# Graph attention plus relational layer: the sort columns' one-hot sums split between the attention loop and the second layer's loop

**Profiler page.** One profiled execution on the slowest core, in us unless ns is written; L12 is line 12 of the kernel. 1 busy time (PEld: TensorE's weight loads), 2 busy tenths in 40 slices (PEclk: granted clock), 3 DMA queues, 4 the chain that ended last, 5 costly groups with the idle time before them and its releaser, 6 DMA issues.

```text
span 1203.6 us, 14594 instructions
## 1 busy us (share of the span) xinstructions
PE 913.2 (76%) x4181; PEld 658.0 (55%) x4181; DVE 767.8 (64%) x2006; ACT 411.1 (34%) x787; POOL 807.6 (67%) x852
## 2 busy tenths in 40 slices
PE   7976799999999999999995656556566565555552
PEld 6633577777777777777764434334344343343431
DVE  6656798888988888888873444444444444444434
ACT  3900476776767767677674000000000000000000
POOL 2166677777777777777701777777777777777770
PEclk9957899999999999999998777886876868878765
DMA  5434565565655656555412333333333333333355
GB/s 180 140 116 119 164 197 181 163 215 158 203 174 170 204 163 212 163 183 183 144 75 88 105 105 105 105 105 104 105 105 105 105 105 105 104 106 105 104 95 130
DMA packets 60902, 165.43 MB, mean 137 GB/s; under 512 B 15270, under 2 KB 27654, under 8 KB 57608
## 3 DMA queue, kind: packets, MB, share of 16 engines
q0 software_dynamic: 40528, 112.46, 33.7%
q1 hardware_dynamic: 19720, 51.95, 12.1%
q10 hardware_dynamic: 592, 0.26, 0.1%
HBM read 131.70 MB, written 33.30 MB: 137 GB/s over the span
## 4 chain that ended last, share of the span: by engine, by line
PE 48%; POOL 31%; issue 12%; DMA 4%; DVE 2%; ACT 1%; DVEq 0%; POOLq 0%; SPq 0%; ACTq 0%
POOL G L419 30%; PE bank L1191 15%; PE bank L1211 14%; PE bank L1104 12%; PE bank L1252 2%; DMA G<-xt_table,idx 2%; POOL G L408 1%; DMA rows<-lof_rows 1%; PE bank L1178 1%; PE bank L1036 1%; PE bank L1201 1%; ACT Hs L895 0%; PE bank L1072 0%; DMA e_dst<-in_dst_dram 0%; PE bank L1093 0%
## 5 line engine op out<-in xcount | busy, mean ns | idle before, releaser
L419 POOL DMA_INDIRECT G<-xt_table,idx x416 | 394.0, 947 | 180.3 <-issue 123.5
L408 POOL DMA_INDIRECT G<-z_table,idx x416 | 400.6, 963 | 138.8 <-issue 128.8
L1252 PE MATMUL bank<-G,scratch 128*128 128x256 f32 x832 | 303.8, 529 | 233.0 <-DMA G<-xt_table,idx 229.1
L1252 PEld LDWEIGHTS bank<-G,scratch 128*128 128x128 f32 x832 | 207.9, 261 | 328.6 <-issue 213.0
L873 DVE TENSOR_TENSOR U<-U,bank 128x256 f32 x416 | 175.1, 421 | 293.6 <-PE bank L1252 273.7
L895 ACT ACTIVATE Hs<-step,nphi 125x417 f16<-125x417 f16 x400 | 220.5, 632 | 0.0
L537 DVE TENSOR_SCALAR Ls<-iota,plo,dig 125x128 f16<-125x128 f16 x800 | 187.5, 330 | 39.1 <-PE bank L1104 39.1
L1191 PE MATMUL bank<-G,scratch 128*128 128x260 f32 x832 | 193.5, 389 | 13.8 <-DVE G L803 13.8
L1191 PEld LDWEIGHTS bank<-G,scratch 128*128 128x128 f32 x832 | 158.1, 193 | 42.8 <-issue 17.7
L1211 PE MATMUL bank<-U,hT 128*128 128x256 f32 x800 | 176.9, 379 | 0.5 <-ACT hT L986 0.5
L1104 PE MATMUL bank<-Hs,Ls 125*128 125x417 f16 x800 | 159.6, 341 | 7.2 <-DVE Ls L537 6.5
(11 more groups left out here) (200 smaller groups left out, 416.1 us busy)
## 6 DMA issues: line engine op xcount, KB each, us to landing
xt_table<-U SPq DMA_DIRECT2D x25, 1024.0 KB, 5.2
rows<-lof_rows SPq DMA_DIRECT2D x22, 544.0 KB, 7.1
G<-z_table,idx POOLq DMA_INDIRECT x416
G<-xt_table,idx POOLq DMA_INDIRECT x416, 2.7
z_table<-U SPq DMA_DIRECT2D x25, 132.0 KB, 1.7
xs<-in_x_dram SPq DMA_DIRECT2D x4, 768.0 KB, 10.7
out_dram<-xs SPq DMA_DIRECT2D x4, 640.0 KB
U<-in_L_gnn_weight_dram SPq DMA_DIRECT2D x2, 1024.0 KB, 7.6
```

Source lines behind the costliest of these rows:

```text
L408: pool.indirect_dma_start(G[:, b % 2 * T + k, :], None, z_table, bass.IndirectOffsetOnAxis(ap=idx0[:, q:q + 1], axis=0),).then_inc(s_g[b % ...
L419: pool.indirect_dma_start(G[:, t % (RB * K), 0:D], None, xt_table, bass.IndirectOffsetOnAxis(ap=idx1[:, t:t + 1], axis=0),).then_inc(s_g1[ ...
L1252: T_.matmul(bank[k % AB][:, 0:D], O[:, s * K + k, :], G[:, s * K + k, 0:D], start=True, stop=True).then_inc(s_agg1, 1)
```

**Starting point.**

- median of three: 1206.23 us
- the profiled execution, time and span: 1205.41 us, 1203.6 us
- mean granted clock of TensorE: 0.86
- TensorE busy: 913.2 us (76%)
- VectorE busy: 767.8 us (64%)
- ScalarE busy: 411.1 us (34%)
- GpSimd busy: 807.6 us (67%)

**Computes.**

```python
h = relu(layernorm(x))
x = x + layer0(h, W, attn, src, dst)      # per head: softmax over the edges of a target, sum of z[src]
h = relu(layernorm(x))
# layer 1, edge_index = stack([src, dst])
row, col = edge_index
xt = einsum('ni,rio->rno', h, weight)
messages = xt[edge_type, col]
out = segment_sum(messages, row, num_segments=3125)
x = x + relu(out + bias)
```

**Patch.** The sort's columns are cut in two kinds. The first 208 columns still sum over all tile limits (now 418, with the limit at tile 224 held twice). The last 192 columns sum only the first 225 limits in the attention loop, which yields the first 224 sorted tiles. The other 193 limits of those 192 columns are summed in the first 192 steps of the second layer's loop: at each step VectorE makes the column's `Ls` once more, ScalarE a short `Hs`, and TensorE two short matmuls. Then the later 192 tiles are worked out, and GpSimd waits for them ahead of gather 224. In the attention loop the columns begin at bucket 2, not 1, so they are spread over 23 buckets and not 24; 6 ranks run within bucket 0 and 6 within bucket 1. The load of the second layer's weights waits for an earlier event.

```diff
 S = 10
+S2 = 8
+NA = 224
+LATE = 192
+LAG = 4
 RANK_BANKS = (4, 2, 3)
-RANKS_AHEAD = 13
+RANK_CUTS = (13, 19, NB)
...
-    return (0, 0) if b == 0 else ((b - 1) * EC // (NB - 1), b * EC // (NB - 1))
+    return (0, 0) if b < 2 else ((b - 2) * EC // (NB - 2), (b - 1) * EC // (NB - 2))
...
-        step16 = sb("step16", [P, NT + 1], f16)
+        step16 = sb("step16", [P, NT + 2], f16)
...
-        U = sb("U", [P, 4 * R * D])
+        U = sb("U", [P, 2 * R * D + NB * EC // 2])
...
+        def steps_of(w, t):
+
+            return NA + 1 if w == 1 and t >= EC - LATE else NT + 2
...
-                    sp.wait_ge(s_placed, 1)
+                    sp.wait_ge(s_sdm, 1)
...
-            pool.wait_ge(s_sorted1, 1)
+            pool.wait_ge(s_sorted1[0], 1)
             pool.wait_ge(s_xtout[0], 16 * (NB // 2 + 1))
             pool.wait_ge(s_xtout[1], 16 * (NB // 2))
             for t in range(NT):
+                if t == NA:
+                    pool.wait_ge(s_sorted1[1], 1)
                 if t >= RB * K and t % K == 0:
                     pool.wait_ge(s_agg1, t - (RB - 1) * K)
...
+            def take_sums(banks, at, link):
+
                 for g in range(2):
-                    link(V.tensor_copy(srt[:, g, :], bank[banks + g][:, 0:NT + 1]))
+                    link(V.tensor_copy(srt[:, g, at], bank[banks + g][:, at]))
+
+            def add_sums(banks, at, link):
+
                 for g in range(2):
-                    link(V.tensor_tensor(srt[:, g, 0:NT], srt[:, g, 1:NT + 1], srt[:, g, 0:NT], ALU.subtract))
-
-                link(V.tensor_scalar(srt[:, 1, 0:NT], srt[:, 1, 0:NT], 0.5, None, ALU.mult))
-                link(V.tensor_scalar(ti[:, 0:NT], srt[:, 1, 0:NT], -1.0, 0.0, ALU.add, ALU.max))
-                link(V.tensor_scalar(srt[:, 1, 0:NT], srt[:, 1, 0:NT], 0.0, NO_NODE, ALU.is_equal, ALU.mult))
-                link(V.tensor_scalar(tj[:, :], ti[:, 0:NT], P - 1, None, ALU.bitwise_and))
-                V.tensor_tensor(lof1[:, 0:NT], srt[:, 1, 0:NT], tj[:, :], ALU.add)
-                link(V.tensor_scalar(ti[:, 0:NT], ti[:, 0:NT], 7, None, ALU.logical_shift_right))
-                link(V.scalar_tensor_tensor(idx1[:, :], srt[:, 0, 0:NT], 8.0, ti[:, 0:NT], ALU.mult, ALU.add))
+                    link(V.tensor_tensor(srt[:, g, at], srt[:, g, at], bank[banks + g][:, at], ALU.add))
+
+            def sorted_tiles(t0, t1, c0, link):
+
+                n, at = t1 - t0, slice(c0, c0 + t1 - t0)
+                out_at = slice(t0, t1)
+                for g in range(2):
+                    link(V.tensor_tensor(srt[:, g, at], srt[:, g, c0 + 1:c0 + n + 1], srt[:, g, at], ALU.subtract))
+
+                link(V.tensor_scalar(srt[:, 1, at], srt[:, 1, at], 0.5, None, ALU.mult))
+                link(V.tensor_scalar(ti[:, 0:n], srt[:, 1, at], -1.0, 0.0, ALU.add, ALU.max))
+                link(V.tensor_scalar(srt[:, 1, at], srt[:, 1, at], 0.0, NO_NODE, ALU.is_equal, ALU.mult))
+                link(V.tensor_scalar(tj[:, 0:n], ti[:, 0:n], P - 1, None, ALU.bitwise_and))
+                V.tensor_tensor(lof1[:, out_at], srt[:, 1, at], tj[:, 0:n], ALU.add)
+                link(V.tensor_scalar(ti[:, 0:n], ti[:, 0:n], 7, None, ALU.logical_shift_right))
+                link(V.scalar_tensor_tensor(idx1[:, out_at], srt[:, 0, at], 8.0, ti[:, 0:n], ALU.mult, ALU.add))
+
+            EARLY, LATER = (0, NA, 0), (NA, NT, NA + 1)
...
-            ranks(1, 0, RANKS_AHEAD)
+            ranks(1, 0, RANK_CUTS[0])
 
             def logits(b):
             for b in range(NB):
                 c0, c1 = columns_of(b)
                 logits(b)
-                if b >= 1:
+                if b >= 2:
                     columns(c0, c0 + 4)
                 if b + 1 < NB:
                     bucket_onehot(b + 1)
                 if b + 2 < NB:
                     bucket_turned(b + 2)
                 messages(b)
-                if b == 0:
-                    ranks(1, RANKS_AHEAD, NB)
+                if b >= 1:
+                    second_norm(b - 1)
+                if b < 2:
+                    ranks(1, RANK_CUTS[b], RANK_CUTS[b + 1])
+                else:
+                    columns(c0 + 4, c1)
+                if b == 1:
                     places(1, own)
                     V.sem_inc(s_placed, 1)
-                else:
-                    second_norm(b - 1)
-                    columns(c0 + 4, c1)
                 finish_bucket(b)
             second_norm(NB - 1)
-            sorted_tiles(1, 6, own)
-            V.sem_inc(s_sorted1, 1)
+            dve.wait_ge(s_srt[1], 1)
+            take_sums(6, slice(0, NT + 2), own)
+            sorted_tiles(*EARLY, own)
+            V.sem_inc(s_sorted1[0], 1)
 
             V.sem_inc(s_acc1, AB)
                 dve.load(regs, bt[1][0:1, ds(t0, K)])
                 return [dve.snap(r, donate=True, min_val=0, max_val=NB - 1) for r in regs]
 
+            def late_column(c, slot):
+
+                dve.wait_ge(s_hotu[1], c + (EC - S2 + 1))
+                for g in range(2):
+                    V.tensor_scalar(Ls[:, slot, g, :], iota16[0:EP, 0:P], plo[1][:, ds(c + (EC - LATE), 1)],
+                                    dig[1][:, g, ds(c + (EC - LATE), 1)], ALU.is_equal, ALU.mult).then_inc(s_L[1], 1)
+
+            def batch(name, first, i, s, late):
+
+                t0 = i * RB * K + (first + s * K)
+                at = (s + 2) % RB * K
+                onehots(iota_ps, lof1, t0 + 2 * K, O[:, at:at + K, :], K).then_inc(s_O1, 1)
+                buckets_of = load_buckets(f"{name}{s}", t0)
+                for k in range(K):
+                    b = buckets_of[k]
+                    dve.wait_ge(s_agg1, t0 + (k + 1))
+                    dve.wait_ge(s_acc1, t0 + (k + AB))
+                    r = acc1[:, ds(b, 1), :].rearrange("p b d -> p (b d)")
+                    V.tensor_tensor(r, r, bank[k % AB][:, 0:D], ALU.add).then_inc(s_acc1, 1)
+                    if late:
+                        late_column(t0 + (k + LAG), (k + LAG) % S2)
+
             dve.wait_ge(s_acc1z, 2)
-            with dve.Fori(0, NBATCH // RB) as i:
+            for c in range(LAG):
+                late_column(c, c)
+            with dve.Fori(0, LATE // (RB * K)) as i:
                 for s in range(RB):
-                    t0 = i * RB * K + s * K
-                    at = (s + 2) % RB * K
-                    onehots(iota_ps, lof1, t0 + 2 * K, O[:, at:at + K, :], K).then_inc(s_O1, 1)
-                    buckets_of = load_buckets(f"dve1{s}", t0)
-                    for k in range(K):
-                        b = buckets_of[k]
-                        dve.wait_ge(s_agg1, t0 + (k + 1))
-                        dve.wait_ge(s_acc1, t0 + (k + AB))
-                        r = acc1[:, ds(b, 1), :].rearrange("p b d -> p (b d)")
-                        V.tensor_tensor(r, r, bank[k % AB][:, 0:D], ALU.add).then_inc(s_acc1, 1)
+                    batch("early", 0, i, s, True)
+            dve.wait_ge(s_srt_late, 1)
+            add_sums(6, slice(NA + 1, NT + 2), own)
+            sorted_tiles(*LATER, own)
+            V.sem_inc(s_sorted1[1], 1)
+            with dve.Fori(0, (NT - LATE) // (RB * K)) as i:
+                for s in range(RB):
+                    batch("late", LATE, i, s, False)
 
...
-                A.activation(Hs[:, slot, 0:NT + 1], step16[0:EP, :], ACT.Sign, bias=nphi[w][:, ds(t, 1)]).then_inc(s_H[w], 1)
+                n = steps_of(w, t)
+                A.activation(Hs[:, slot, 0:n], step16[0:EP, 0:n], ACT.Sign, bias=nphi[w][:, ds(t, 1)]).then_inc(s_H[w], 1)
...
             weigh(0)
+            weigh(1)
+            deviation1(0)
+            next_h(0)
+            copy_hT1(0)
             act.wait_ge(s_placed, 1)
-            for b in range(1, NB):
+            for b in range(2, NB):
                 c0, c1 = columns_of(b)
-                if b >= 2:
-                    copy_xt(b - 2, 0, 2)
+                copy_xt(b - 2, 0, 2)
                 weigh(b)
                 steps(c0, c0 + 4)
-                if b >= 2:
-                    copy_xt(b - 2, 2, 4)
+                copy_xt(b - 2, 2, 4)
                 deviation1(b - 1)
                 steps(c0 + 4, c0 + 10)
...
+            with act.Fori(0, LATE // S2) as i:
+                for k in range(S2):
+                    act.wait_ge(s_hotu[1], i * S2 + (k + EC - S2 + 1))
+                    A.activation(Hs[:, k, 0:NT - NA + 1], step16[0:EP, NA + 1:NT + 2], ACT.Sign,
+                                 bias=nphi[1][:, ds(i * S2 + (k + EC - LATE), 1)]).then_inc(s_H[1], 1)
...
                 pe.wait_ge(s_L[w], t * 2 + 2)
                 pe.wait_ge(s_H[w], t + 1)
+                n = steps_of(w, t)
                 for g in range(2):
-                    last = T_.matmul(bank[banks + g][:, 0:NT + 1], Ls[:, slot, g, :], Hs[:, slot, 0:NT + 1], start=False, stop=False)
+                    last = T_.matmul(bank[banks + g][:, 0:n], Ls[:, slot, g, :], Hs[:, slot, 0:n], start=False, stop=False)
                 last.then_inc(s_hotu[w], 1)
 
```

(120 more changed lines are left out.)

**Outcome.** The kernel now needs 0.99% less time.

The change makes the kernel about 1% faster: 1194.57 us as a median of four (1193.38 to 1196.96) against 1206.69 us (1203.76 to 1209.92), a ratio of 0.9901 with a 95% interval of 0.9872 to 0.9931. Measured again with the experiments the ratio was 0.9901 again (0.9875 to 0.9927).

What follows compares the result with a forecast made beforehand. GpSimd's gathers were taken to bound the kernel nearly throughout. Taking 5 to 6 us off the wait between the loops and 8 to 10 us off early waits summed to 14 us, giving 1192 us, range 1184 to 1214.

Steps and rivals of the forecast that it cites:

- a sum of 14 us: Whole kernel: 5 to 6 us off the wait between the loops plus 8 to 10 us of early waits.
- The stretch between the loops: Behind the attention loop's last gather: 68 shorter matmuls at 0.09 us less each take 5 to 6 us off 53.7.
- a short matmul was put at 0.11 us: TensorE's column matmuls: 225 of 417 columns leave about 0.11 us of 0.198 each; 384 give back some 35 us.
- The early waits: Start of the attention loop: 8 to 10 of the 10.1 us GpSimd waits for the first buckets' aggregations go.
- The 7 us for six ranks: Bucket 0 in the attention loop: ranks spread over two buckets end it some 7 us sooner.
- Full columns that cost nothing: Attention loop: shortening is worth nothing where GpSimd sets the pace; it counts only in the last two buckets.
- The second loop: Added work fits each step's 1.25 us from GpSimd: VectorE about 1.04, TensorE 0.73 plus 0.2 to 0.35.
- The rival: Second loop: VectorE needs 1.4 us or more a step, 192 steps lose 29 us, less 14: 1221 us; slower 0.19.
- The break at tile 192: Second loop: the break is hidden behind the gathers already in flight.

**Why the prediction was right, and where steps of it were not.**

The prediction was 1192 us, faster, from a sum of 14 us; measured were 1194.57 and, repeated, 1193.39 us, a gain of 11 to 12 us. **The main cause: in the attention loop GpSimd's gathers and TensorE's work for a bucket take almost the same time, so the change gains at the two ends of the loop, about 5 us behind the last gather and 3 to 7 us at the start. The start is kept only because the short columns let TensorE catch up.** (A column is 125 edges of the sort, two matmuls on TensorE.) That one part without the other falls short shows it. Spreading the ranks and columns with every column full gained nothing (1206.78 against 1207.15 us), short columns with the ranks as before gained 2.8 us (1204.38 us), and both together gain 12.

**The stretch between the loops: the total came out, in part by luck.** The prediction took 5 to 6 us off the 53.7 us for which GpSimd stood until the last rows of the table were stored, all of it from shorter columns behind the last gather. The wait was 48.4 us in one execution and 49.2 in another, 4.5 to 5.3 us less. The timelines, before and then after, from the start of bucket 23's aggregation to the first gather of the second loop, split this:

```profile
601.62 7.62 PE L1191 MATMUL bank<-G,scratch 128*128 128x260 f32 x34
...
655.31 0.95 POOL L419 DMA_INDIRECT G<-xt_table,idx  x1 [53.70 <-DMA xt_table<-U]
```

```profile
596.70 7.69 PE L1264 MATMUL bank<-G,scratch 128*128 128x260 f32 x34
...
646.67 0.94 POOL L430 DMA_INDIRECT G<-xt_table,idx  x1 [48.43 <-DMA xt_table<-U]
```

It is 53.7 us before and 50.0 after (50.0 in the second execution too), so 3.7 us are gained within this stretch. The matmuls of the columns in it, 60 before, give 3.0 of them, and a wait of TensorE for ScalarE, 2.0 us before and 1.2 after, 0.8. The rest of the gain is TensorE's place: it began this aggregation 1.0 us after the start of GpSimd's last gather before, and 0.6 us ahead of it after (0.1 us behind it in the second execution). That comes from the short columns of the buckets ahead of 23, which the prediction had put at nothing: with full columns there, and those of buckets 23 and 24 short, TensorE began it 5.2 us behind the gather, and the same 50.0 us followed.

The matmuls give less than forecast because a short matmul was put at 0.11 us by its share of columns, and measured 0.137 (52.8 us for 384), so it saves 0.06 us and not 0.09. The timeline in bucket 23 shows why. The first 14 weight loads (PEld), those of seven columns, take 1.55 us, 0.11 each as forecast. After them a pair of loads comes every 0.37 us. ScalarE's step function of 225 elements takes 2.73 / 7 = 0.39 us; the last of these seven ends at 607.88, and the last pair is loaded at 607.99. VectorE's last `Ls` was done at 606.51, four pairs earlier. So from there on it is most likely `Hs` that TensorE waits for, whose making shrinks less than the matmul; that was not tried by itself.

```profile
604.57 1.37 PEld L1170 LDWEIGHTS bank<-Hs,Ls 125*128 125x128 f16 x14
...
605.08 1.43 DVE L548 TENSOR_SCALAR Ls<-iota,plo,dig 125x128 f16<-125x128 f16 x6 [0.86 <-PE bank L1170]
...
605.15 2.73 ACT L952 ACTIVATE Hs<-step,nphi 125x225 f16<-125x225 f16 x7
...
606.87 0.13 PEld L1170 LDWEIGHTS bank<-Hs,Ls 125*128 125x128 f16 x2 [0.25 <-issue]
...
607.24 0.13 PEld L1170 LDWEIGHTS bank<-Hs,Ls 125*128 125x128 f16 x2 [0.24 <-issue]
```

**The early waits: the term that was mis-sized.** The prediction let 8 to 10 of 10.1 us of waits for buckets 2 and 3 go, with bucket 0 done 7 us sooner. In two executions 2.5 and 6.5 us went (waits of 7.58 and 3.59 us). Bucket 0's aggregation, 17.8 us long before, was shorter by 1.9 and by 4.4 us. The 7 us for six ranks that leave are 1.2 us each, and no run shows that much. In the trace of before, once the clock had risen, a rank and one tile's aggregation together came every 1.12 us:

```profile
103.58 0.70 PE L1191 MATMUL bank<-G,scratch 128*128 128x260 f32 x2
...
104.70 0.71 PE L1191 MATMUL bank<-G,scratch 128*128 128x260 f32 x2
```

The tile stays, and takes 0.45 us of this (7.6 us for 17). So six ranks are worth 4 us at this clock, which is near the 4.4 of the execution whose clock rose about as early as before. In the other the clock rose later. TensorE's timeline of that execution, bucket 0, shows two paces for the same group of one rank and two tiles' aggregation:

```profile
97.23 2.10 PE L1264 MATMUL bank<-G,scratch 128*128 128x260 f32 x4
...
100.12 2.10 PE L1264 MATMUL bank<-G,scratch 128*128 128x260 f32 x4
...
106.22 1.14 PE L1264 MATMUL bank<-G,scratch 128*128 128x260 f32 x4
...
107.78 1.14 PE L1264 MATMUL bank<-G,scratch 128*128 128x260 f32 x4
```

The groups follow each other at 2.9 us first, at a granted clock of 0.50 (1.2 GHz), and at 1.56 us after it rose to 1.00 (2.4 GHz). In the trace of before the clock was 1.00 from 100 to 110 us; in this execution it rose within the stretch from 100 to 105 us (0.62). TensorE then stood idle for 7.9 us for bucket 1's messages, and worked at 0.50 again until after 130 us. With 32 matmuls that nothing reads put into that idle stretch, the clock from 110 to 130 us was 1.00 in one execution, and 0.99 and then 0.84 in another; the 4.5 us wait ahead of bucket 3 was gone in both, and ahead of bucket 2, before these matmuls, 0.4 and 1.9 us were left. The Trainium skill, in "TensorE: Matmul & The Clock Gate", section "What's actually happening", says that the clock is set by how busy the engine has been recently; these traces agree, with 0.50 behind the idle stretch of 7.9 us and 0.84 to 1.00 where it was filled. Yet no gain clear of noise came of it: side by side, six executions each, the medians were 1192.64 us with those matmuls and 1193.39 us without.

**Full columns that cost nothing: wrong.** The prediction said that shorter columns are worth nothing wherever GpSimd sets the pace, and count only in the last two buckets. With only those two short (32 columns instead of 192) the kernel took 1201.71 us, 7 to 8 us more than the whole change. The step missed that the change itself loads TensorE more in each bucket: 400 columns over 23 buckets are 17.4 in each instead of 16.7. With full columns, 18 of them in a bucket, TensorE took 22.1 us from one aggregation to the next without a gap, against 21.5 us of GpSimd's gathers. In the old trace TensorE never held GpSimd up after bucket 3, and that was read as slack for good. TensorE's and GpSimd's timelines of the kernel before show how little it was (the scores, L1178, follow the end of a bucket's aggregation; the L408 rows are the first gathers of buckets 4 and 16, which need buckets 2 and 14):

```profile
160.32 0.58 PE L1178 MATMUL bank<-sd,OT 128*128 128x24 bf16 x17
...
161.48 0.94 POOL L408 DMA_INDIRECT G<-z_table,idx  x1 [0.30 <-issue]
...
416.81 0.58 PE L1178 MATMUL bank<-sd,OT 128*128 128x24 bf16 x17
...
419.72 0.95 POOL L408 DMA_INDIRECT G<-z_table,idx  x1 [0.31 <-issue]
```

TensorE was 1.2 us ahead at bucket 4 and 2.9 at bucket 16, and it had not one wait from 400 to 600 us. A few tenths of a microsecond more a bucket eat such a lead. Read in the same way, the kernel after had 2.4 us at bucket 4, 0.4 (no lead, as GpSimd waited) at bucket 12, and 4.3 again at bucket 24, behind the short columns. With only 32 short columns it stayed at 0.4 from there to the end. In that kernel GpSimd waited 7.2 us for aggregations from 300 us on, 13 times (in it are 13 of its own gaps of 0.3), and the stretch between the loops took 55.1 us instead of 49.4. In the change itself the short columns begin at bucket 14, the last such wait is at 395 us, and nothing is late at the end of the loop. The prediction's total came near because it counted the start as kept, which is true only with these columns short. That the change had this condition built in was luck, as far as the prediction's sum goes.

**The second loop: right.** The prediction expected room for the added work: VectorE 1.04 us a step, TensorE 0.93 to 1.08, GpSimd 1.25. VectorE was busy 78.05 us of 100 with 80 late columns (0.98 us a step) and TensorE 69.99 us (0.87). GpSimd issued 81 gathers in that stretch and 81 in one without late columns, and the loop took 548.4 us after and 548.3 us before. The rival, 1.4 us or more a step for VectorE and 1221 us in all, did not come true. The break at tile 192 is hidden, as forecast: none of GpSimd's 416 gathers of this loop waited for the later tiles. The time of a gather's row is not its transfer: it takes 0.95 us here and the data land 2.7 us after issue. The Trainium skill says in "Perfetto Trace Analysis", section "DMA Instruction — SWDGE (GPSIMD)", that this row ends when the descriptors have been made, and not when the data have moved; the two numbers agree with that.

**What stays open.** Short columns with the ranks as before gained 2.8 us in the median although the stretch between the loops was 5.3 us shorter in the trace. The single execution looked at had the clock at 0.58 from 100 to 110 us and early waits of 15.3 us. Whether that is usual for this kernel was not measured. The kernel before was traced in one execution, so the 3 to 7 us gained at the start rest on that one: short columns with the ranks as before, which have the same start, needed 79.4 us from the first gather to bucket 3's where before needed 74.7.

**What to carry to other kernels.**

Where two engines in a loop have nearly the same time for a pass (here 21.5 us of gathers, and TensorE 21.4 to 22.1 by the number of columns), the one that waits for nothing in the trace is not the only bound. Work out the other's time per pass after the change, multiply the excess by the passes, and compare it with the lead that it has over the first (here 1 to 4 us). Work moved from such a loop into a later one was free here, as the busiest engine that took it up stayed below the time of the engine that sets the pace (0.98 us of VectorE a step against GpSimd's 1.25). And price what leaves a stretch by the clock that this stretch will have, not by the pace it had once the clock had risen.

**What the runs showed of the hardware.**

Executions of one kernel differed by several microseconds in the moment when TensorE's granted clock rose to 1.00: from 100 to 110 us it was 0.81 in one execution of the change and 1.00 in another, and the two waits at the start of the loop were 7.58 and 3.59 us together. A matmul of 225 columns took only 31% less than one of 417 in the steady loop (0.137 against 0.198 us), though it has 46% fewer columns. Where the operands had been made ahead it took 0.11 us; behind that a pair came every 0.37 us, most likely at the pace of ScalarE's step function, 0.39 us each.
